# State-space scan block with attention and experts: the stores of the B and C rows cut into one transfer per direction

### Which function is being tuned?

```python
xs = jnp.stack([x0, x1, x0[..., ::-1], x1[..., ::-1]], 1)      # 4 directions, L = 2304
dbl = jnp.einsum('bkdl,kcd->bkcl', xs, x_proj_W)
dts, Bmat, Cmat = jnp.split(dbl, [R, R + N], axis=2)           # R = 4, N = 16
delta = jax.nn.softplus(jnp.einsum('bkrl,kdr->bkdl', dts, dt_W) + dt_b[None, :, :, None])
...
def step(h, inp):
    d, u, Bv, Cv = inp
    dA = jnp.exp(d[..., None] * A)
    h = h * dA + (d * u)[..., None] * Bv[:, :, None, :]
    return (h, jnp.einsum('bkdn,bkn->bkd', h, Cv))
```

### What does the change do?

The two rearranged DRAM views, which join the two directions of a pair, are dropped. For each of the two directions of the pair and each half, one transfer of 16 rows goes to the same place in DRAM as before. The counts that the semaphores of these stores are waited on follow: eight transfers of 16 each make 128 a group.

```diff
-        bcd = P["bc"].rearrange("u (r p) b n l -> u p b r n l", p=PAIRS)
-        cutd = P["cut"].rearrange("u (r p) a n l -> u p a r n l", p=PAIRS)
...
-                for b in range(2):
-                    sp.dma_start(bcd[u, p, b], bc[g % 2][64 * b:64 * b + 32, :]).then_inc(bc_out[g % 2], 16)
-                for a in range(2):
-                    sp.dma_start(cutd[u, p, a], cut[g % 2][64 * a:64 * a + 32, :].bitcast(F32)).then_inc(bc_out[g % 2], 16)
+                for r in range(2):
+                    for b in range(2):
+                        at = 64 * b + N * r
+                        sp.dma_start(P["bc"][u, p + 2 * r, b], bc[g % 2][at:at + N, :]).then_inc(bc_out[g % 2], 16)
+                        sp.dma_start(P["cut"][u, p + 2 * r, b], cut[g % 2][at:at + N, :].bitcast(F32)).then_inc(bc_out[g % 2], 16)
...
-                sp.wait_ge(bc_out[k], 64 * (G // 2))
+                sp.wait_ge(bc_out[k], 128 * (G // 2))
...
-                    act.wait_ge(bc_out[g % 2], 64 * (g // 2))
+                    act.wait_ge(bc_out[g % 2], 128 * (g // 2))
```

### Where does the old version spend its time?

One profiled execution on the slowest core, in us unless ns is written; L12 is line 12 of the kernel. 1 busy time (PEld: TensorE's weight loads), 2 busy tenths in 40 slices (PEclk: granted clock), 3 DMA queues, 4 the chain that ended last, 5 costly groups with the idle time before them and its releaser, 6 DMA issues. The chain is left out here.

```text
span 6085.3 us, 82887 instructions
## 1 busy us (share of the span) xinstructions
PE 5142.6 (85%) x21636; PEld 3426.2 (56%) x21636; DVE 4226.7 (69%) x4057; ACT 3776.1 (62%) x8178; POOL 4233.8 (70%) x2702
## 2 busy tenths in 40 slices
PE   4766479999899898999998998976899999965997
PEld 2333145555555555555555555543478888844776
DVE  3666579999999999999999999977531111153333
ACT  2665578888888888888888888863522222222233
POOL 0466679999999999999999999975234444412343
PEclk8888589999999999999999999998999999985898
DMA  3454477777777777777777777766300000013213
GB/s 96 142 186 180 184 238 247 248 248 247 244 246 251 237 250 242 246 252 237 249 246 244 250 245 250 246 222 229 108 11 0 0 0 0 0 54 95 75 58 130
DMA packets 390221, 1054.77 MB, mean 173 GB/s; under 512 B 51214, under 2 KB 81967, under 8 KB 385664
## 3 DMA queue, kind: packets, MB, share of 16 engines
q1 hardware_dynamic: 375536, 1019.18, 51.1%
q0 software_dynamic: 7584, 20.72, 1.1%
q10 hardware_dynamic: 6640, 9.74, 0.4%
HBM read 873.95 MB, written 175.51 MB: 172 GB/s over the span
## 5 line engine op out<-in xcount | busy, mean ns | idle before, releaser
L910 POOL TENSOR_TENSOR scan_hc<-scan_h,scan_c_rep 128x768 f32<-128x768 f32 x1536 | 2749.3, 1822 | 236.8 <-PE scan_ps_y L741 179.6
L741 PE MATMUL scan_ps_y<-scan_hc,keep_ident 128*128 128x512 f32 (+1 forms) x6144 | 2218.7, 489 | 23.7 <-ACT scan_y L776 23.4
L875 DVE TENSOR_TENSOR_SCAN scan_h<-scan_da,scan_h,scan_ps_p 128x768 f32<-128x768 f32 x896 | 1567.5, 1793 | 0.0
L741 PEld LDWEIGHTS scan_ps_y<-scan_hc,keep_ident 128*128 128x128 f32 x6144 | 1067.4, 190 | 823.7 <-issue 738.5
L793 ACT ACTIVATE scan_warm<-scan_du_t 128x128 f32<-128x128 f32 x4608 | 1423.6, 388 | 37.4 <-PE scan_ps_p L732 31.6
L832 ACT ACTIVATE scan_da<-scan_dd,layer_a_neg 128x768 f32<-128x768 f32 x1344 | 1184.6, 922 | 4.9 <-issue 4.1
L1459 POOL TENSOR_TENSOR attn_e_lo<-attn_e,attn_e_hi 128x512 fp32r<-128x512 f32 x324 | 417.5, 1288 | 600.0 <-DVE attn_e_hi L1450 600.0
L732 PE MATMUL scan_ps_p<-keep_ident,scan_warm 128*128 128x128 f32 x4608 | 646.5, 277 | 222.4 <-DVE scan_h L875 221.5
L875 DVE TENSOR_TENSOR_SCAN scan_h<-scan_da,scan_ps_p 128x768 f32<-128x768 f32 x448 | 758.3, 1733 | 2.2 <-ACT scan_da L832 2.0
L732 PEld LDWEIGHTS scan_ps_p<-keep_ident,scan_warm 128*128 128x128 f32 x4608 | 532.0, 141 | 371.9 <-issue 157.2
L854 DVE TENSOR_TENSOR scan_ps_p<-scan_ps_p,scan_dd 128x768 f32<-128x768 f32 x576 | 546.4, 949 | 186.3 <-PE scan_ps_p L724 185.2
(11 more groups left out here) (328 smaller groups left out, 6978.4 us busy)
## 6 DMA issues: line engine op xcount, KB each, us to landing
scan_c_rep<-bc_dram SPq DMA_DIRECT2D x1536, 384.0 KB, 4.2
scan_dd<-dd_dram SPq DMA_DIRECT2D x96, 768.0 KB, 5.6
scan_b_rep<-bc_dram SPq DMA_DIRECT2D x192, 384.0 KB, 4.8
dd_dram<-delta_de SPq DMA_DIRECT2D x96, 384.0 KB, 6.6
dd_dram<-delta_du SPq DMA_DIRECT2D x96, 384.0 KB, 15.8
y_dram<-scan_y SPq DMA_DIRECT2D x96, 384.0 KB, 4.5
mid_nat<-y_dram SPq DMA_DIRECT2D x48, 384.0 KB, 5.5
delta_img<-xn_dram SPq DMA_DIRECT2D x16, 576.0 KB, 10.0
```

The costliest lines, as they stand in the source:

```text
L741: mm = pe.matmul(ps_y[:, lo:hi], keep["ident"][:, :], hc[t % HR][:, lo:hi], start=n == 0, stop=n == N - 1)
L875: dve.tensor_tensor_scan(view(h[n]), view(x), view(y), start, ALU.mult, ALU.add).then_inc(scan_done, 1)
L910: pool.tensor_tensor(hc[t % HR][:, :], h[t % N][:, :], c_rep[t % CR][:, :], ALU.mult).then_inc(hc_done, 1)
```

### What were the times without the change?

| | before |
|---|---|
| time, median of 3 | 6098.89 us |
| time of the profiled execution | 6087.03 us |
| its span | 6085.3 us |
| PE / DVE / ACT / POOL busy | 85% / 69% / 62% / 70% |
| B and C stores (bc and cut) | 32 + 32 transfers of 288 KB |
| de and du stores | 96 + 96 transfers of 384 KB |
| first / last start of VectorE's L542 (the first operation on a piece) | 176.5 / 739.9 us |
| delta stage, waits of VectorE L542 for ScalarE | 76.2 us, 52 times |

### Faster or slower?

Run time went down by 1.0%.

With the change the kernel takes 6030.99 us (median of 4 runs, 6025.21 to 6031.65) against 6097.23 us before (median of 4, 6092.05 to 6102.95): ratio 0.9898, 95% interval 0.9885 to 0.9910. That is 66 us saved. The forecast was 97 us saved and a time between 5986 and 6030 us. The measured time lies 1 us above that range and the saving is a third smaller than forecast: the stores behaved as forecast, but a part of the waits behind them did not go away.

The account below looks back on a forecast made before the run. The prediction took the delta stage to be held by its B/C stores on 2 of 16 DMA engines. Saving 95% of VectorE's 101.6 us of store waits gave 6098.9 - 97 = 6002 us, 8 in 10 between 5986 and 6030.

Parts of the forecast that it names:

- The cause of the slow stores: B/C stores of the delta stage: work dealt out along the outer dimension of 2, so 2 of 16 engines, about 22 us.
- The strongest case against: B/C stores: 16 rows an engine, each transfer on one engine, 44 us a group, 139 us slower; chance of slower 0.03.
- How it reached the time: Delta stores queue behind B/C stores; VectorE waits 101.6 us for their buffers; a group takes 35.3 us, without these waits 29.0.
- the 8 x 0.8 us of the forecast: SyncE's issue time for the eight B/C stores of a group, within some 20 us a group in all.
- The forecast of 3 to 5 us for the bytes themselves: A group's 1152 KB of B/C stores, expected on 16 engines after the change, against about 22 us before.
- the 101.6 us were taken as a term of their own: VectorE's nine waits for delta stores: 95% counted as saved, since a few may fall to ScalarE or GpSimd.
- the 76.2 us of waits for ScalarE: VectorE's waits for ScalarE between groups of the delta stage, expected to stay at 76.2 us.
- the tail stays: End of the delta stage: GpSimd needs its 22 us after VectorE's last piece in any case.
- The stretch behind the delta stage: The scan, most of the span, expected to be untouched because the DRAM layout is the same.

### Why was the prediction right about the stores and wrong in the size of the saving?

In short: the kernel went from 6097.2 to 6031.0 us because VectorE no longer stands 101.6 us waiting for stores that two DMA engines carried. It did not gain all of these, because its waits for ScalarE grew by 39.5 us in their place.

**The cause of the slow stores, right.** The prediction said that the work of a transfer is dealt out to the DMA engines along its outermost dimension. In the kernel before, each B/C store went to a DRAM view whose outer dimension is 2 (the two directions), and such a transfer uses few DMA engines: during the first four of them the engines were 0.13 busy at 53 GB/s, which is 2 of 16, and the 1152 KB issued from 171.1 us on took until about 195 us, some 24 us. With 16 rows as the outer dimension the share was 0.74 to 0.80, and the same bytes were gone in 9 us. It is the outer dimension and not the number or size of the transfers: four transfers with an outer dimension of 32 took 6023.9 us (ratio 0.9884), eight with an outer dimension of 2 took 6089.2 us (ratio 0.9994). The Trainium skill says the same ("DMA: Bandwidth & Descriptors", section "Why a DMA increments its semaphore by 16 and not by 1"): a transfer issued by SyncE uses as many engines, up to 16, as divide the slowest dimension of both its sides, and always the lowest-numbered ones. By that rule 32 rows on one side and 2 x 16 on the other give 2 engines, the same two for all four transfers, and the trace agrees, with 0.13. The strongest case against was that work is dealt out by 16 rows an engine, so that each new transfer would sit on one engine. The 0.13 doesn't speak against that, since 32 rows would then give 2 engines as well. The run with four transfers of 32 rows to one place does: that rule would give it 2 engines a transfer again, and it reached a share of 0.95 and 309 GB/s.

Both fast forms also differ from the slow ones in two other ways: their rows lie together in DRAM, and their pattern has one dimension of rows and not two. No run changed these alone, but other transfers of the kernel before speak against them. A delta store goes to 128 rows that lie apart in DRAM, and such stores filled the engines to 0.92 (364 GB/s, 756 to 768 us). A load of y rows behind the scan reads three dimensions of DRAM, 128 rows outermost, in pieces that lie apart, and has the 1152 KB of the four slow stores; it landed in a median of 7.1 us. The window of those stores, and the row of those loads:

```profile
756.00:768.00 12.00, 0.00 (x0) 0.00 (x0) 0.00 (x0) 0.00 (x0) 6.28 (x4) 0.50 0.92 364
...
f_hi<-y_dram SPq DMA_DIRECT2D x8, 1152.0 KB, 7.1
```

**How it reached the time, right.** The twelve delta stores of a group follow on the same queue. Behind the slow stores their landing took a median of 6.6 us (`de`) and 15.8 us (`du`), and with the change 2.6 and 3.2. VectorE reuses the delta buffers of two groups back and stood 101.6 us for them; after the change it stands 0 us. The eight issues a group in place of four cost nothing, as said: they take 6.7 us a group, near the 8 x 0.8 us of the forecast, and SyncE, which issues a delta store in 0.33 to 0.46 us most of the time, still has to wait for GpSimd. The forecast of 3 to 5 us for the bytes themselves was too low, against 9 us measured, but that was without effect: the four transfers of 32 rows needed 5.5 us, and the kernel was as fast within the noise.

**The step that failed: the 101.6 us were taken as a term of their own.** The prediction took 95% of VectorE's store waits as saved, left 5% for waits on other engines that may lie behind them, and let the 76.2 us of waits for ScalarE stay. Measured, 39% of the 101.6 us came back as waits for ScalarE. A wait for two things is put down to the one that came last. Here is VectorE's first operation on a piece in the kernel before, with the idle time ahead of it, over two group boundaries:

```profile
346.37 0.69 DVE L542 TENSOR_SCALAR delta_du<-delta_ps_e 128x512 f32<-128x512 f32 x1 [7.71 <-ACT delta_ps_e L493]
...
388.69 0.69 DVE L542 TENSOR_SCALAR delta_du<-delta_ps_e 128x512 f32<-128x512 f32 x1 [16.05 <-DMA dd_dram<-delta_du]
```

and the same two boundaries in the kernel after:

```profile
338.76 0.69 DVE L541 TENSOR_SCALAR delta_du<-delta_ps_e 128x512 f32<-128x512 f32 x1 [7.71 <-ACT delta_ps_e L492]
...
369.23 0.69 DVE L541 TENSOR_SCALAR delta_du<-delta_ps_e 128x512 f32<-128x512 f32 x1 [4.17 <-ACT delta_ps_e L492]
```

Where the kernel before waits 16.05 us for a store, the changed kernel still waits 4.17 us for ScalarE. What ScalarE does there stands in its timeline after the change:

```profile
361.20 1.28 ACT L477 ACT_TABLE_LOAD   x1
362.50 4.24 ACT L477 ACTIVATE delta_du<-delta_du 128x1536 f32<-128x1536 f32 x3
366.64 0.58 ACT L472 ACTIVATE delta_mag<-delta_ps_a 128x512 f32<-128x512 f32 x1
367.23 1.28 ACT L492 ACT_TABLE_LOAD   x1
368.52 0.60 ACT L492 ACTIVATE delta_ps_e<-delta_mag 128x512 f32<-128x512 f32 x1
```

A table load, three logarithms, a second load, and only then the exponential that VectorE needs. All nine store waits of the kernel before lay at such group boundaries and covered this. At the same nine boundaries the changed kernel waits 46.4 us for ScalarE; elsewhere its waits for ScalarE fell by 6.9, and 115.7 - 76.2 = 39.5 us is the sum. So of 101.6 us only 62 were to be had. With the logarithms left out as well, the kernel of before took 6091.7 us (ratio 1.0004: its store waits grew from 101.6 to 152.4 us as the others fell from 76.2 to 26.5), and the changed kernel took 34 us less than with them. One edit, no gain before and 34 us after: a wait that lies under a longer one costs nothing until the longer one is gone.

**The account closes.** From the traces (us; VectorE's own part is the interval less its waits on that operation for stores and ScalarE):

| kernel | first to last piece of VectorE | waits in it | rest | last piece to the scan's first load | from there to the end |
|---|---|---|---|---|---|
| before | 563.4 | 177.8 | 385.6 | 39.8 | 5305.6 |
| after | 502.5 | 115.7 | 386.8 | 28.4 | 5316.4 |
| four transfers, outer dimension 32 | 512.6 | 127.2 | 385.4 | 28.4 | 5313.7 |
| eight transfers, outer dimension 2 | 560.0 | 173.9 | 386.1 | 41.1 | 5314.9 |
| before, no logarithms | 564.0 | 178.9 | 385.1 | 40.7 | 5307.5 |
| after, no logarithms | 479.9 | 94.8 | 385.1 | 26.8 | 5312.5 |

VectorE's own part is the same within 1.7 us in all six, so the waits account for the whole change of the interval.

**A second step that failed, the other way: "the tail stays".** It shrank by 11.4 us, from 39.8 to 28.4. GpSimd needs its time behind VectorE in any case, but in the kernel before SyncE was a group behind, and it issued the last store at 768.0 us, 7.5 us after GpSimd's last operation had begun. After the change the last store is issued at 701.4 us, 2.2 us after that operation's begin. From VectorE's last piece to GpSimd's last operation it is 20.6 us in both, so that part of the forecast held.

**What remains.** The stretch behind the delta stage was taken as untouched, and nothing in it was changed. In the profiled pair it is 10.8 us longer after the change, which hides the gain of the tail. It varies nearly as much between kernels of the same kind (5305.6 to 5314.9 us in the three with narrow stores; 5312.5 to 5316.4 in the three with wide ones), so whether any of it comes from the change stays open. The profiled saving is 60.9 + 11.4 - 10.8, and 0.4 us at the start, 61.9 us in all; the timed medians give 66. Put right, the forecast's sum is 62 + 11 = 73 us, about 6026 us, with the stretch behind left as it was.

### What carries over to other kernels?

Look at the DMA share while a transfer stands alone: 0.13 was 2 of 16 engines here, and an outer dimension of 16 or of 32 rows on both sides was the cure, even at the price of twice as many transfers. A mean share of only about 0.5 together with issues of 2.4 us (median of the `du` stores) went with two overloaded engines here. And before a wait is booked as gain, read what else the engine would have been waiting for at the same moment: compare a boundary where the wait occurs with its neighbour where it doesn't.

### What did the runs show of the hardware that was not expected?

- The issue time of 1.05 us that the prediction took for a free queue was itself a limited one. In the kernel before, between 756 and 768 us, the stores went out at the rate of the engines (0.92 busy, 364 GB/s, one 384 KB store in 1.07 us). With the narrow stores gone the same instruction mostly took 0.33 to 0.46 us. The eight B/C stores of a group took 0.36 to 1.42 us each, even the first ones, with nothing else under way.

- Stores of 16 whole rows keep the engines busy but move less. In the changed kernel they moved 140 GB/s at a share of 0.80 (175 to 180 us), where 32 rows to one place reached 309 GB/s at 0.95 (171 to 173 us), and the two engines of the kernel before 53 GB/s at 0.13. The 1152 KB took 9 us, 5.5 us and 24 us. The issuing alone takes 6.7 us for eight transfers and 2.9 us for four, which may be a part of it. What lies behind it wasn't tried; with the stores off the path it costs nothing here, and the timed runs of the two wide forms overlap (6025 to 6032 and 6017 to 6031 us).
